# A fused cross-attention and mixture-of-experts layer: side tasks, routing, weight splits and one extra score quad moved to other blocks

### Which function is being tuned?

```python
xn = layernorm(x)
q, k, v = xn @ Wq.T + bq, ctx @ Wk.T + bk, ctx @ Wv.T + bv
attn = softmax(where(mask, q @ k.T / sqrt(8), -inf)) @ v          # per head
x1 = x + tanh(g_xattn) * (attn @ Wo.T + bo)
h = layernorm(x1)
probs = softmax(h @ router_w + router_b)                          # 16 experts
combine = top-4 of probs, divided by their sum, else 0
y = sum over e of combine[:, e] * (gelu(h @ w1[e] + b1[e]) @ w2[e] + b2[e])
out = x1 + tanh(g_ffn) * y
```

### What was edited?

`CATCH_UP` is the block in which one quad more is made; it goes from 5 to 9. For blocks below 12 the transpose of the maxima is issued behind the block's quad and not ahead of it. In each batch the transpose of `xn` goes from block 0 of a batch to block 6 of the batch before, and that of `x1` from block 4 to block 5; in batch 0 the key projection for batch 2 goes from block 1 to block 4. The weight splits begin one batch earlier. Routing of the first half keeps its first part in batch 6, and its other five parts go to blocks 1 to 3 of batch 7; its transposed weights follow at block 4 of batch 7 and not 5, their copies at block 5 and not 6.

```diff
-CATCH_UP = 5
+CATCH_UP = 9
+MAX_EARLY = 12
-SPLIT_IN = {2: (0, 2), 3: (2, 4), 4: (4, 6), 5: (6, 8), 6: (8, 11), 7: (11, 16)}
+SPLIT_IN = {1: (0, 2), 2: (2, 4), 3: (4, 6), 4: (6, 8), 5: (8, 10), 6: (10, 12), 7: (12, 16)}
-PARTS = 6
...
-            for_act = {0: ("xn_t", b + 2), 1: ("k", b + 2), 2: ("q", b + 2), 3: ("attn_t", b - 1), 4: ("x1_t", b - 2),
+            for_act = {1: ("k", b + 2), 2: ("q", b + 2), 3: ("attn_t", b - 1), 5: ("x1_t", b - 2), 6: ("xn_t", b + 3),
                        7: ("v", b + 1)}
+            if b == 1:
+                for_act[0] = ("xn_t", 3)
             for_dve = {1: ("heads_t0", b - 1), 2: ("heads_t1", b - 1), 3: ("max_t", 2 * b + 1), 5: ("wo", b - 1),
                        6: ("logits", b - 2), 7: ("max_t", 2 * b + 2)}
             if b == 0:
-                for_act = {1: ("k", 2), 5: ("xn_t", 2), 6: ("q", 2), 7: ("v", 1)}
+                for_act = {4: ("k", 2), 5: ("xn_t", 2), 6: ("q", 2), 7: ("v", 1)}
...
-            is_max = for_dve is not None and for_dve[0] == "max_t"
+            is_max = for_dve is not None and for_dve[0] == "max_t" and k >= MAX_EARLY
...
-                if b == B - 2 and kk != 1 and kk < PARTS + 1:
-                    router(0, max(kk - 1, 0))
-                if b == B - 1 and kk == 6:
+                if b == B - 2 and kk == 0:
+                    router(0, 0)
+                if b == B - 1 and 1 <= kk < 4:
+                    for part in ((1,), (2, 3), (4, 5))[kk - 1]:
+                        router(0, part)
+                if b == B - 1 and kk == 5:
                     weights_out(0, [banks[:, 2, :], banks[:, 3, :]])
...
-                    if name == "max_t":
+                    if name == "max_t" and k >= MAX_EARLY:
                         transpose_max(at, next_bank(name, at))
...
                         scores(among, masked)
+                    if name == "max_t" and k < MAX_EARLY:
+                        transpose_max(at, next_bank(name, at))
                     scores_t(HG * k + 2, masked)
...
-                    if k == B * BLOCKS - 3:
+                    if k == B * BLOCKS - 4:
                         pe.wait_ge(max_done, B * BLOCKS)
                         transpose_weights(0, [banks[:, 2, :], banks[:, 3, :]])
```

### What does the profiler show before the change?

The page is one execution under the profiler, slowest core; times in us unless marked ns, Lnnn a source line. Parts: engine busy times, 40 slices in busy tenths (PEclk is TensorE's granted clock), DMA queues, the critical chain, the costliest instruction groups (busy, mean ns, idle before and its releaser), DMA issues.

```text
span 477.5 us, 8281 instructions
## 1 busy us (share of the span) xinstructions
PE 415.8 (87%) x2908; PEld 282.1 (59%) x2908; DVE 376.8 (79%) x494; ACT 321.6 (67%) x483; POOL 144.2 (30%) x255
## 2 busy tenths in 40 slices
PE   4256859999999999998878899979999999999993
PEld 2023435555555555555444467756888888888882
DVE  5565896787878878788896239999788888888885
ACT  2313646778777777877657775876677777777771
POOL 6321034527568474747138720100000000000000
PEclk9999987999999999999899999999999999999998
DMA  7565633353575355656063184205255542223102
GB/s 262 178 154 163 172 99 98 89 155 92 153 215 162 113 189 170 206 148 217 25 202 103 33 271 171 88 2 176 72 197 195 192 144 89 93 110 101 49 1 91
DMA packets 42746, 64.98 MB, mean 136 GB/s; under 512 B 9696, under 2 KB 21360, under 8 KB 42512
## 3 DMA queue, kind: packets, MB, share of 16 engines
q1 hardware_dynamic: 41440, 63.75, 43.0%
q10 hardware_dynamic: 1264, 0.67, 0.5%
HBM read 47.49 MB, written 17.69 MB: 137 GB/s over the span
## 4 chain that ended last, share of the span: by engine, by line
PE 59%; DVE 27%; ACT 5%; issue 4%; DMA 3%; SPq 1%; DVEq 0%; ACTq 0%
DVE maxes L832 18%; PE banks L1300 16%; PE banks L1171 9%; PE banks L1205 7%; PE banks L1190 6%; PE banks L1287 5%; PE banks L1289 5%; PE banks L1288 5%; ACT probs L643 4%; DVE probs L1014 3%; DVE k_pad L1018 2%; PE banks L1095 2%; PE banks L1099 2%; PE banks L1106 1%; DMA k_rows<-k_lo 1%
## 5 line engine op out<-in xcount | busy, mean ns | idle before, releaser
L643 ACT ACTIVATE probs<-banks 128x512 f32<-128x512 f32 x256 | 139.0, 595 | 67.6 <-PE banks L1190 66.4
L832 DVE TENSOR_REDUCE maxes<-banks 128x4 f32<-128x2048 f32 x64 | 146.4, 2288 | 39.5 <-PE banks L1171 38.4
L1014 DVE TENSOR_TENSOR probs<-probs,v_one 128x1024 f32<-128x1024 f32 x64 | 78.3, 1225 | 13.6 <-ACT probs L717 12.5
L723 ACT ACTIVATE k_pad<-probs 128x1024 fp32r<-128x1024 f32 x64 | 67.9, 1062 | 29.1 <-PE banks L1300 18.1
L1018 DVE TENSOR_TENSOR k_pad<-probs,k_pad 128x1024 fp32r<-128x1024 f32 x64 | 78.9, 1232 | 7.3 <-ACT k_pad L723 1.9
L717 ACT ACTIVATE probs<-banks,b 128x1024 f32<-128x1024 f32 x64 | 71.4, 1117 | 17.2 <-PE banks L1289 17.2
L1205 PE MATMUL banks<-probs,v_one 128*32 128x256 f32 x1024 | 71.1, 397 | 0.0
L1190 PEld LDWEIGHTS banks<-q_shift,k_pad 64*128 64x128 f32 x512 | 44.3, 194 | 44.5 <-issue 27.8
L1171 PE MATMUL banks<-k_pad,q_stack 64*128 64x512 f32 x256 | 51.2, 478 | 21.8 <-DVE maxes L832 16.6
L1190 PE MATMUL banks<-q_shift,k_pad 64*128 64x256 f32 x512 | 62.7, 321 | 7.6 <-ACT probs L643 4.2
L1300 PE MATMUL banks<-k_pad 128*128 128x512 f32 x192 | 49.7, 396 | 4.1 <-DVE k_pad L1018 4.1
(11 more groups left out here) (141 smaller groups left out, 510.7 us busy)
## 6 DMA issues: line engine op xcount, KB each, us to landing
v_one<-expert_weights SPq DMA_DIRECT2D x32, 512.0 KB, 3.7
k_pad<-k_rows SPq DMA_DIRECT2D x128, 64.0 KB, 2.2
k_rows<-k_hi SPq DMA_DIRECT2D x16, 256.0 KB, 3.0
q_stack<-q_rows SPq DMA_DIRECT2D x32, 128.0 KB
w_raw<-in_experts SPq DMA_DIRECT2D x16, 256.0 KB, 3.8
k_pad<-w_kept SPq DMA_DIRECT2D x16, 256.0 KB, 5.0
w_kept<-w_hi SPq DMA_DIRECT2D x12, 256.0 KB, 3.6
w_kept<-w_lo SPq DMA_DIRECT2D x12, 256.0 KB, 3.9
```

What stands on the lines that cost most here:

```text
L643: act.activation(probs[:, kt:kt + 2, i, :], bank_of("unit", u).rearrange("p (k q) -> p k q", k=2), ACT.Exp, scale=SCALE).then_inc(exp_done, 1)
L723: act.activation(g_hi[:, v % 2, :], gw[v % 2], ACT.Copy).then_inc(g_hi_ok, 1)
L832: dve.tensor_reduce(maxes[:, b % 2, qt, g, :], sc, AX_X, ALU.max).then_inc(max_done, 1)
L1014: dve.tensor_tensor(gw[v % 2], gel[v % 2], cw[v // MT % CWBUFS], ALU.mult).then_inc(gw_ok, 1)
```

### How fast was the old version?

| what | value |
|---|---|
| time, median of 3 runs | 478.9 us (478.44 to 479.13) |
| profiled execution, its own time | 479.31 us |
| span of the profile | 477.5 us, mean granted clock 0.982 |
| TensorE matmul busy | 415.8 us (87%) |
| VectorE busy | 376.8 us (79%) |
| ScalarE busy | 321.6 us (67%) |
| GpSimd busy | 144.2 us (30%) |
| row maxima (L832) | 64 of 2288 ns, 146.4 us |
| granted clock, 50 to 100 us, and 200 to 240 us | 0.90 and 0.96 |

### Faster or slower?

Change in run time: +1.5%.

The changed kernel takes 486.37 us (median of 4 runs, 483.13 to 487.63) where the kernel before took 479.01 us in the same session (478.44 to 483.41). The ratio is 1.0148, 95% interval 1.011 to 1.0186: slower by 7 us. On a second chip it was 486.02 against 478.46 us, ratio 1.0137 (1.0085 to 1.0188).

A forecast was written before the change was run, and what follows sets the result against it. Attention was taken as bound by a loop of row maximum on VectorE and next score quad on TensorE; 478.9 - 4.0 - 1.5 - 0.5 + 1.0 + 2.0 = 475.9 us, taken as 475.3, range 470.5 to 479.6.

The forecast's parts named there:

- Routing leaves the loop of maxima: Batch 6: moving all but routing's first part behind the last row maximum, where VectorE is nearly idle, gains 4.0 us.
- Blocks 5 and 6 become two-task blocks: Attention, six batches: block 5 loses up to 0.47 us, block 6 less; 0.35 a batch, 2.0 us lost in all.
- The start: First batches: hidden key projection gains 1.5 us, later catching-up quad gains 0.5, maxima's transposes behind the quad lose 1.0.
- The weight splits: Splits begun a batch earlier run on GpSimd, off the path that sets the time: 0 us.
- The other side: Two-task blocks lose 1.5 us a batch, 9 in six, and routing delays the last shift: about 482 us; slower 0.17.

### Why was the prediction wrong?

The forecast was 475.3 us with a range of 470.5 to 479.6, with a chance of 0.73 that it is faster; the time was 486.4, slower by 1.4 to 1.5%. The main cause of the loss is that three parts of routing were put ahead of the last shift (`q_shift`, which takes the last maxima off the queries) on VectorE. With those parts moved behind that shift and nothing else changed, the kernel took 480.5 us, ratio 1.0035 instead of 1.014 to 1.015: 5 of the 7 us. On a second chip the loss was the same (ratio 1.0137).

- *Routing leaves the loop of maxima, 4.0 us gained, as VectorE is nearly idle behind the last maximum.* The gain in the loop was there: eight maxima of batch 6 took 27.7 us instead of 32.2. The step that failed is the word idle. VectorE was idle in amount, but the next thing in its order, the last shift, is what frees the bank for the next units. Routing delayed it by 3.4 us against the last maximum, TensorE stood 2.67 us for it, and then worked at the low level of its clock: granted 0.74, 0.50 and 0.74 in the three 5 us windows from 260 us, where before it was 1.00. The fall is there in all three profiles in which the shift was late, and in none of the five in which it was not. The product with the values took 1.93 us instead of 1.07, the weights' transposes 1.88 instead of 1.04; that is 3.8 us more by block 62. The forecast had no term for the tail, the stretch from the last row maximum to the first matmul of the experts; it is 7.95 us longer in the profile.
- *The size of that gain.* With routing put back in batch 6 of the changed kernel, eight maxima took 29.4 us at a clock of 1.00, against 27.7 without it. With the start alone changed on the kernel before (the additional quad, the transposes of the first maxima and one key projection), so with routing and the two tasks where they were before, they took 30.2 us at 1.00; with the tasks there and routing in batch 7, 27.3. Routing in the loop thus costs 1.7 us beside the moved tasks and 2.9 without them. The 4.0 came from the 32.2 us of one profiled execution with a low-clock stretch in that batch (0.91 from 220 to 240 us); 2.0 of the 32.2 are gone at 1.00, about half of what I had booked to routing.
- *Blocks 5 and 6 become two-task blocks, 0.35 us in a batch, 2.0 in all.* The mechanism is right and the size too small: in batches 2 to 4 a batch takes 0.99 us more, and block 5 alone 0.61 in batch 5, about 4 by the last maximum. I had taken 3.67 us for a two-task block and 3.20 for the loop; in block 5 the next maximum now comes after 3.74 us instead of 3.12, and the maximum of block 7, which I had left out, after 4.17 instead of 3.84, behind the second new task of block 6. In the tail the moved tasks cost time only together with the low clock: it is 29.31 us with them and 26.30 without where the shift is late, but 23.58 with and 23.86 without where it is not. These are single profiled executions, and that with 26.30 was one of 3.1 us below its kernel's median. The last x1 transpose waited 1.44 us for GpSimd in the changed kernel, 0.26 before; with the tasks back and routing behind the shift it waited 1.25 us for ScalarE, so that wait is not the tasks' price. With the two tasks, the transposes of `xn` and `x1`, back in blocks 0 and 4 the kernel took 479.96 us, ratio 1.0065: 3 to 4 us.
- *The start, 1.0 us gained on balance.* Right in direction, and in size within the interval: on the kernel before alone it gave a ratio of 0.996 (0.9928 to 0.9992), 1.9 us. The key projection fell from 2.00 to 1.13 us and off the chain of waits.
- *The weight splits, 0.* The forecast looked only at GpSimd's own time. Four splits run in batch 7, where VectorE now does the routing, and some of VectorE's operations that overlap one are long. That splits begin a batch earlier did not bring this about: before the change five ran in batch 7. It is routing that moved beside them. The scan took 1.42 us beside a split, 0.42 behind it or in batch 6. The comparison into `rt` took 0.72 instead of 0.29, the negated maxima 1.30 instead of 0.18 at the shortest. GpSimd's timeline of the changed kernel shows the splits that end with them:

```profile
256.12 1.27 POOL L541 TENSOR_TENSOR w_lo<-w_raw,w_hi 128x512 fp32r<-128x512 f32 x1
...
258.98 1.28 POOL L541 TENSOR_TENSOR w_lo<-w_raw,w_hi 128x512 fp32r<-128x512 f32 x1
...
260.96 1.26 POOL L541 TENSOR_TENSOR w_lo<-w_raw,w_hi 128x512 fp32r<-128x512 f32 x1
```

  They end at 257.39, 260.26 and 262.22, the three VectorE operations at 257.43, 260.40 and 262.50. The Trainium skill, SBUF — State Buffer, section Who interferes with whom, says that a VectorE instruction with two SBUF inputs contends with a GpSimd instruction that reads SBUF, and that the pair of ports which the two engines share is an exclusive lock. By that rule the comparison and the scan (two inputs each) agree, and the excess of the two, 0.43 + 1.00 us, is 1.4 of the 3.4 us of delay. No run took the splits away, so this share is read from the times and not tested.
- *The other side: the two-task blocks lose more and routing delays the last shift, about 482.* Both happened, in other sizes. The two-task blocks lost about 4 us up to the last maximum, where this case took 9, and the delay, which had no price in it, cost most. What was missing is the clock: it fell during the delay, and the moved tasks then ran at the low level too.

With routing behind the last shift and both tasks back in their old blocks the kernel took 476.87 us, ratio 0.9972 (0.993 to 1.0013), no better than the start alone. So routing in batch 7 brought nothing measurable even where it delays no shift. The 2.9 us that it frees in the loop are lost again: 2.5 in the tail, 23.86 us against 21.35 with the start alone, most of it a wait of 1.90 us for the routing weights, whose transpose stands at block 60 of 64, and 1.1 behind the tail, 201.54 us against 200.41. Whether the latter belongs to the earlier splits, to the change of the experts' start or to the spread of executions stays open.

### What carries over to other kernels?

Before work is moved into an engine's idle time, look at the next instruction in that engine's order and at who waits for it; here the idle time behind the last big operation ended in a short one on which all else hung. Small work placed directly behind that short one cost 5 us less here than directly ahead of it. A slot for a side task has room only if the rotation of banks has room too: here a second task in block 5 cost a wait for an exponential (3.74 us to the next maximum instead of 3.12), and an emptied block won nothing (3.21 us in block 4, 3.20 before). And a stretch is priced from an execution at one clock level; compare it with another batch at the same level before its excess is booked to what stands in it.

### What did the runs show of the hardware?

- The granted clock of TensorE fell to its low level, 1.2 GHz against 2.4, while the engine stood 2.67 us with shorter waits ahead (2.06 of 5 us busy), and stayed there for some 10 us (0.74, 0.50 and 0.74 of three windows of 5 us) although TensorE was then busy for 4.22 and 4.48 of 5 us. With routing behind the last shift and the tasks in their old blocks a wait of 1.90 us (2.92 of 5 us busy) left the clock at 1.00. With the tasks alone in their old blocks the same late shift was followed by a stretch of about 3.4 us only (0.87 of 10 us and 0.92 of 5). The Trainium skill, TensorE: Matmul & The Clock Gate, Part 1, says that activity releases the throttle and idleness brings it back, at a point that varies from run to run; the fall behind the wait of 2.67 us agrees.
- One kernel's executions differed by 7 us (475.4 to 482.3 for the kernel before, 31 runs). The low clock need not fall on the same stretch in two profiled executions: from 220 to 240 us the kernel before shows 0.91, and with the start alone changed it is 1.00 there.
- Up to about 50 us the granted clock of the profile does not tell the level. It reads 1.00 from 20 to 40 us in five of the eight profiles and 0.50 to 0.59 in three, but the matmuls take the same time in all: the four of the quad at 32 us 1.22 us, against 0.73 later, and the product with the values at 46 to 48 us 1.73 to 1.93 us against 1.07. So mean granted clocks such as 0.954 and 0.982 are not to be compared between these kernels without a look at durations.
- Side by side, single VectorE operations end just behind a GpSimd one that they overlap (0.04, 0.14 and 0.28 us behind it) and take up to 1.1 us more than elsewhere, a negation of 16 columns (1.30 us, 0.18 at the shortest) among them.
